# Graph network with two layers on one core: the old rows and their own apply product are added up beside layer 0

**Profiler page.** One profiled execution on the slowest core, in us unless ns is written; L12 is line 12 of the kernel. 1 busy time (PEld: TensorE's weight loads), 2 busy tenths in 40 slices (PEclk: granted clock), 3 DMA queues, 4 the chain that ended last, 5 costly groups with the idle time before them and its releaser, 6 DMA issues.

```text
span 8541.3 us, 114672 instructions
## 1 busy us (share of the span) xinstructions
PE 5242.9 (61%) x26549; PEld 4040.4 (47%) x26549; DVE 3571.2 (42%) x13889; ACT 1110.0 (13%) x1838; POOL 6178.8 (72%) x6510
## 2 busy tenths in 40 slices
PE   4887888888878888887844444444444444444444
PEld 3655656565556556555634333333333333333333
DVE  6344443333443443443444434333333333333336
ACT  2222222222222222222210000000000000000001
POOL 2777777777777777777657777777777777777773
PEclk9989989899988999999955555555555555555555
DMA  5333333333333333333332222222222222222222
GB/s 158 95 79 77 79 77 78 78 79 80 78 78 79 79 78 80 78 88 104 83 94 67 66 65 64 54 53 53 53 53 53 53 53 53 53 53 53 53 53 71
DMA packets 393173, 613.42 MB, mean 72 GB/s; under 512 B 171379, under 2 KB 248927, under 8 KB 392223
## 3 DMA queue, kind: packets, MB, share of 16 engines
q0 software_dynamic: 206336, 422.99, 19.3%
q1 hardware_dynamic: 186784, 189.85, 8.1%
HBM read 576.45 MB, written 35.92 MB: 72 GB/s over the span
## 4 chain that ended last, share of the span: by engine, by line
POOL 60%; issue 23%; PE 8%; DMA 5%; DVE 2%; POOLq 1%; SPq 1%; DVEq 0%; ACT 0%; ACTq 0%
POOL rows_ring L449 60%; PE bank L907 3%; DMA rows_ring<-p_table,idx 3%; PE bank L969 2%; DMA idx<-in_src_ring 2%; PE bank L966 1%; PE bank L904 1%; PE bank L1031 1%; POOLq L443 0%; DVE acc L629 0%; SPq L330 0%; DVE xq L629 0%; POOLq L445 0%; DVE acc L614 0%; DVE stat L597 0%
## 5 line engine op out<-in xcount | busy, mean ns | idle before, releaser
L449 POOL DMA_INDIRECT rows_ring<-p_table,idx x3224 | 3071.4, 953 | 1147.5 <-issue 1088.7
L780 DVE TENSOR_TENSOR acc<-acc,bank 128x128 f32 x6448 | 1834.1, 284 | 4833.6 <-PE bank L907 4818.1
L449 POOL DMA_INDIRECT rows_ring<-h_table,idx x3224 | 3054.4, 947 | 1026.7 <-issue 982.1
L907 PE MATMUL bank<-onehot,rows_ring 128*128 128x128 f32 x6448 | 1646.7, 436 | 2326.8 <-DMA rows_ring<-h_table,idx 2324.5
L907 PEld LDWEIGHTS bank<-onehot,rows_ring 128*128 128x128 f32 x6448 | 1415.6, 323 | 2557.2 <-issue 2313.8
L783 DVE TENSOR_SCALAR onehot<-iota,dloc,coef 128x128 f32<-128x128 f32 x6448 | 2339.1, 367 | 20.9 <-ACT coef L503 18.8
L907 PEld LDWEIGHTS bank<-wmat,work 128*128 128x128 f32 x7248 | 1098.6, 218 | 48.4 <-DVE acc L848 9.2
L907 PE MATMUL bank<-wmat,work 128*128 128x128 f32 x7248 | 1094.7, 302 | 11.4 <-DVE acc L848 9.8
L969 PE MATMUL bank<-work,we_sb 64*128 64x512 f32 x1612 | 983.3, 692 | 0.0
L966 PE MATMUL bank<-ident,rows_ring 128*128 128x128 f32 x3224 | 544.7, 294 | 645.4 <-DMA rows_ring<-p_table,idx 640.2
L907 PE MATMUL bank<-onehot,work 128*128 128x128 f32 x6448 | 936.0, 293 | 2.5 <-DVE onehot L783 2.4
(11 more groups left out here) (118 smaller groups left out, 839.4 us busy)
## 6 DMA issues: line engine op xcount, KB each, us to landing
work<-in_edge_t SPq DMA_DIRECT2D x403, 256.0 KB
rows_ring<-p_table,idx POOLq DMA_INDIRECT x3224
rows_ring<-h_table,idx POOLq DMA_INDIRECT x3224, 2.5
idx<-in_src_ring SPq DMA_DIRECT2D x404, 8.0 KB, 1.6
ht_rows<-rows_ring SPq DMA_DIRECT2D x25, 256.0 KB, 2.4
p_table<-rows_ring SPq DMA_DIRECT2D x25, 256.0 KB, 2.5
work<-ht_rows SPq DMA_DIRECT2D x25, 256.0 KB, 2.6
h_table<-work SPq DMA_DIRECT2D x25, 256.0 KB, 2.3
```

The source lines that it names most:

```text
L449: pool.indirect_dma_start(out=rows_ring[:, 16 * h + G * k + j, :], out_offset=None, in_=table[:, :], in_offset=bass.IndirectOffsetOnAxis(a ...
L780: dve.tensor_tensor(win, win, ps_agg[k % 2][:, j * P:(j + 1) * P], ALU.add).then_inc(added, 1)
L907: ins = pe.matmul(tiles(dst)[t], left[t], right[t] if isinstance(right, list) else right, start=bias is None and n == 0, stop=n == len(pai ...
```

**Timings so far.**

- median of 3 runs: 8544.93 us (8541.47 to 8547.64)
- the profiled execution's own time: 8543.12 us
- its span: 8541.3 us
- PE busy: 5242.9 us (61%)
- DVE busy: 3571.2 us (42%)
- ACT busy: 1110.0 us (13%)
- POOL busy: 6178.8 us (72%)
- chain that ended last: POOL 60%, issue 23%, PE 8%, DMA 5%, DVE 2%
- mean granted TensorE clock: 0.714

**Reference program.**

```python
h = relu(layernorm(x))
m = relu(concat([h[src], edge_attr_64], 1) @ W_msg_w.T + W_msg_b)
m = relu(m @ W_msg2_w.T + W_msg2_b)
h_neigh = segment_sum(m, dst) / maximum(segment_count(dst), 1)
x1 = x + concat([h, h_neigh], 1) @ W_apply_w.T + W_apply_b      # layer 0

h = relu(layernorm(x1))
alpha = segment_softmax(edge_weight, dst)
agg = normalize(segment_sum(alpha * h[src], dst))
comb = normalize(0.5 * (h @ W_self + b_self + agg @ W_nb + b_nb))
out = x1 + layernorm(comb) * gamma + beta                       # layer 1
```

**Patch.** A step of the softmax now comes every 4 bodies instead of every 8. In the 25 bodies from body 51 on, SyncE loads one batch of stored turned rows and one of `x` at the head of its body, TensorE makes the batch's own apply product at the end of its body, and VectorE adds it to `x` after its own. Since there is one buffer for the turned rows, SyncE waits ahead of each load for the addition of the batch before. Between the layers TensorE makes only the product of the sums, read straight from `acc`; the statistics are closed in five chunks, and ScalarE applies scale, bias and relu to each tile of a closed chunk. The weights of layer 1 are staged during layer 0 and turned after the fourth product.

```diff
-        def bodies(eng, body, between=()):
+        def bodies(eng, body, between=(), beside=None):
...
+            beside = beside or body
+            beside(PRE)
+            with eng.Fori(PRE + 1, PRE + NBATCH - 1) as i:
+                beside(i)
+            beside(PRE + NBATCH - 1)
+            with eng.Fori(PRE + NBATCH, NBODY) as i:
+                body(i)
...
-        STRIDE = 8
+        CHUNKS1 = [range(0, 6), range(6, 12), range(12, 18), range(18, 23), range(23, NBATCH)]
+
+        def columns(arr, chunk):
+            return arr[:, chunk[0] * G:(chunk[-1] + 1) * G]
+
+        STRIDE = 4
         at_step = [1 + STRIDE * (n + 1) for n in range(11)]
+        PRE = at_step[-1] + 6
...
+                c = i - PRE if isinstance(i, int) else None
+                if c is not None and 0 <= c < NBATCH:
+                    load_pre(c)
+                edges0(i)
+
+            def load_pre(c):
+                if later(c):
+                    sp.wait_ge(S["pre_added"], c)
+                sp.dma_start(ht_in, ht_rows[ds(c * P, P), :]).then_inc(S["ht_loaded"], 16)
+                if not isinstance(c, int) or c < NBATCH - 1:
+                    sp.dma_start(xq[:, ds(c * G, G), :], table_rows(x, c)).then_inc(S["x_reloaded"], 16)
+                else:
+                    sp.dma_start(xq[:, NTF - 1, :], x[(NTF - 1) * P:NTF * P, :]).then_inc(S["x_reloaded"], 16)
+                    sp.dma_start(xq[0:NREST, NTF, :], x[NTF * P:N, :]).then_inc(S["x_reloaded"], 16)
+
+            def edges0(i):
                 for h in range(2):
...
-            def reload_x():
-                sp.wait_ge(S["pad_zeroed"], 2)
-                for n in range(4):
-                    sp.dma_start(xq[:, parts[n]:parts[n + 1], :], tiled(x, parts[n], parts[n + 1])).then_inc(S["x_reloaded"], 16)
-                sp.dma_start(xq[0:NREST, NTF, :], x[NTF * P:N, :]).then_inc(S["x_reloaded"], 16)
...
+            def reuse_x():
+                sp.wait_ge(S["pad_zeroed"], 2)
+                stage_scalars(1)
+                loads0(PRE)
+
+            for stop, what in ((2, load_soft), (at_step[-1] + 1, lambda: store_scalars(1)), (PRE, reuse_x)):
                 with sp.Fori(at, stop) as i:
                     loads0(i)
                 at = stop
                 what()
-
-
-            def load_ht(c, h, i):
-                if later(c, 4):
-                    sp.wait_ge(S["x1_in_psum"], c - 3)
-                else:
-                    sp.wait_ge(S["m1t_in_psum"], NG)
-                sp.dma_start(ht_in[h], ht_rows[ds(c * P, P), :]).then_inc(S2["ht_loaded"][h], 16)
-
-            rounds(sp, load_ht, 4)
-            sp.wait_ge(S["sums0_added"], T)
-            stage_scalars(1)
+            with sp.Fori(PRE + 1, PRE + NBATCH - 1) as i:
+                load_pre(i - PRE)
+                edges0(i)
+            loads0(PRE + NBATCH - 1)
+            with sp.Fori(PRE + NBATCH, NBODY) as i:
+                edges0(i)
+            edges0(NBODY)
+            sp.wait_ge(S["m1t_in_psum"], NG)
             for h in range(2):
...
-                pool.wait_ge(S["x1_sums_copied"], c + 1)
+                pool.wait_ge(S["x1_in_psum"], c + 1)
...
-            copy_sums(S["x1_sums_copied"], S["x1_in_psum"])
             fill(1)
-            act.wait_ge(S["var1_ready"], 1)
-            act.activation(sc_a[:, :], var[:, :], ACT.Sqrt, bias=eps[:, :]).then_inc(S["root1_ready"], 1)
-
-            def table_h2(c, h, i):
-                act.wait_ge(S["normed1_ready"], c + 1)
-                if later(c, 4):
-                    act.wait_ge(S2["h2_stored"][h], 16 * i)
-                act.activation(h2_out[h], normed1[h % 2], ACT.Relu).then_inc(S["h2_ready"], 1)
-
-            rounds(act, table_h2, 4)
+
+            def scaled_rows(dst, src, c, func):
+                for t in range(G):
+                    at = c * G + t
+                    ins = act.activation(dst(t), src(t), func, bias=mean[:, at:at + 1], scale=sc_a[:, at:at + 1])
+                return ins
+
+            for n, chunk in enumerate(CHUNKS1):
+                act.wait_ge(S["var1_ready"], n + 1)
+                act.activation(columns(sc_a, chunk), columns(var, chunk), ACT.Sqrt, bias=eps[:, :], scale=1.0 / P).then_inc(S["root1_ready"], 1)
+                act.wait_ge(S["scale1_ready"], n + 1)
+                for c in chunk:
+                    h = c % 4
+                    if c >= 4:
+                        act.wait_ge(S2["h2_stored"][h], 16 * (c // 4))
+                    scaled_rows(lambda t: four(h2_out[h])[:, t, :], lambda t: xq[:, c * G + t, :], c, ACT.Relu).then_inc(S["h2_ready"], 1)
...
+            def layer0_and_pre(i):
+                c = i - PRE
+                layer0(i)
+                dve.wait_ge(S["pre_in_psum"], c + 1)
+                dve.wait_ge(S["x_reloaded"], 16 * c + (32 if isinstance(c, int) and c == NBATCH - 1 else 16))
+                dve.tensor_tensor(q_rows(c), q_rows(c), four(ps_z[0][:, :]), ALU.add).then_inc(S["pre_added"], 1)
...
-            bodies(dve, layer0, [*zip(at_step, steps), (at_step[-1] + 3, clear_last_tiles)])
-
-
-            dve.wait_ge(S["x_reloaded"], 80)
-
-            def x1(c, h, i):
+            bodies(dve, layer0, [*zip(at_step, steps), (at_step[-1] + 3, clear_last_tiles)], beside=layer0_and_pre)
+
+            def raw_stats(n, chunk):
+
+                me, se, mo, so = (stat6[:, chunk[0] * G:(chunk[-1] + 1) * G, j] for j in (1, 2, 4, 5))
+                mu, v = columns(mean, chunk), columns(var, chunk)
+                link(dve.tensor_tensor(mu, me, mo, ALU.subtract))
+                link(dve.scalar_tensor_tensor(v, mu, P / 4.0, mu, ALU.mult, ALU.mult))
+                link(dve.tensor_tensor(v, v, se, ALU.add))
+                return mu, v, me, mo, so
+
+            def x1_sum(c):
                 dve.wait_ge(S["x1_in_psum"], c + 1)
-                ins = dve.tensor_tensor(q_rows(c), q_rows(c), four(ps_z[h][:, :]), ALU.add)
+                rows4 = xq[:, c * G:c * G + G, :]
+                dve.tensor_tensor(rows4, rows4, four(ps_z[c % 2][:, :]), ALU.add).then_inc(S["x1_added"], 1)
+
+            def x1_scale(n, chunk):
+                r, mu = columns(sc_a, chunk), columns(mean, chunk)
+                dve.wait_ge(S["root1_ready"], n + 1)
+                link(dve.reciprocal(r, r))
+                dve.scalar_tensor_tensor(mu, mu, -0.5, r, ALU.mult, ALU.mult).then_inc(S["scale1_ready"], 1)
+
+            x1_sum(0)
+            for n, chunk in enumerate(CHUNKS1):
+                for c in chunk:
+                    if c + 1 < NBATCH:
+                        x1_sum(c + 1)
+                    dve.wait_ge(S["x1_added"], c + 1)
+                    for t in range(G):
+                        ins = dve.bn_stats(stat6[:, c * G + t, :], xq[:, c * G + t, :])
+                    if n and c == chunk[0]:
+                        x1_scale(n - 1, CHUNKS1[n - 1])
                 link(ins)
-                dve.sem_inc(S["x1_added"], 1)
-                row_stats(q_tile, c)
-
-            order.rounds(x1, 2)
-            link(dve.memset(keep[:, 2:3], 0.0))
-            mean_and_var()
-            dve.sem_inc(S["var1_ready"], 1)
-            dve.wait_ge(S["root1_ready"], 1)
-            link(dve.reciprocal(sc_a[:, :], sc_a[:, :]))
-
-            def norm1(c, h, i):
-                if later(c, 2):
-                    dve.wait_ge(S["h2_ready"], c - 1)
-                normalise(lambda t: four(normed1[h])[:, t, :], q_tile, c, sc_a).then_inc(S["normed1_ready"], 1)
-
-            pairs(dve, norm1)
+                mu, v, me, mo, so = raw_stats(n, chunk)
+                link(dve.tensor_tensor(mu, me, mo, ALU.add))
+                dve.tensor_tensor(v, v, so, ALU.add).then_inc(S["var1_ready"], 1)
+            x1_scale(n, chunk)
...
+            def layer0_and_pre(i):
+                c = i - PRE
+                layer0(i)
+                pe.wait_ge(S["ht_loaded"], 16 * c + 16)
+                if later(c):
+                    pe.wait_ge(S["pre_added"], c)
+                products(ps_z[0][:, :], [(tiles(ht_in), w["wa1"])], "b_apply").then_inc(S["pre_in_psum"], 1)
+
             between = {}
             for n, (step, back) in enumerate(((1, 0), (2, 1), (5, 0), (6, 1))):
                 between[at_step[step]] = lambda n=n, back=back: carry(3 + n, back)
-            bodies(pe, layer0, between)
-
-            def x1(c, h, i):
-                pe.wait_ge(S2["ht_loaded"][h], 16 * i + 16)
-                pe.wait_ge(S["x1_sums_copied"], c + 1)
-                if later(c, 2):
+            bodies(pe, layer0, between, beside=layer0_and_pre)
+
+            pe.wait_ge(S["sums0_added"], T)
+            pe.wait_ge(S["pre_added"], NBATCH)
+            for c in range(NBATCH):
+                if c == 4:
+                    fill(1)
+                if c >= 2:
                     pe.wait_ge(S["x1_added"], c - 1)
-                products(ps_z[h % 2][:, :], [(tiles(ht_in[h]), w["wa1"]), (tiles(sums_in[h % 2]), w["wa2"])], "b_apply").then_inc(S["x1_in_psum"], 1)
-
```

(27 more changed lines are left out.)

**Forecast.** GpSimd's gathers were taken to pace both layers. The span of 8545 us, plus 336 us of standstill in 24 bodies, minus 31 us between the layers, gave 8850 us, range 8780 to 8920 us.

**Effect.** The kernel now needs 3.1% more time.

The changed kernel takes 8813.14 us (median of 8 runs, 8809.78 to 8818.66) against 8546.66 us for the kernel before (8 runs): a ratio of 1.0314, with a 95% interval of 1.0303 to 1.0325. It is slower, by 266 us. Its profiled execution took 8818.37 us, with a span of 8816.5 us, 275.2 us above the span before.

The account below looks back on a forecast made before the run.

Parts of the forecast that it names:

- The main cause: Inside layer 0: SyncE's new wait for the previous batch's addition holds the index load, leaving GpSimd without indices, 336 us.
- The length of a pause: Head of a body in layer 0: GpSimd stands still about 14 us, in 24 bodies, 336 us.
- Addition, issues, landing and start: After a body's sums: addition 0.7 us, three DMA issues of about 0.4 us, index landing 1.6 us or more.
- The seam between the layers: From layer 0's last gather to layer 1's first: 110 us before, layer 1's gather to start about 31 us earlier.
- VectorE set the pace for all 25 batches: Between the layers: one addition and four statistics, 1.75 us a batch, 44 us for 25 batches.
- the last store and the gather's start: End of the stretch between the layers: 12 us, together with ScalarE's last tiles.
- TensorE's added product: TensorE's extra product per batch inside layer 0: hides in its idle time, adding nothing to the sum.

**Why the prediction was right, and where its terms were off.**

Forecast were 8850 us, with 8780 to 8920 us as the range, and the measured time is 8813.14 us. The direction, the cause and the range held, but some terms of the sum were off, and the time came within 37 us of the forecast partly by luck: errors cancelled in two terms.

- **The main cause: a wait put ahead of another load in SyncE's queue.** SyncE waits at the head of a body until VectorE has added the batch of the body before. This addition comes last in its body, behind that body's last gather, and the indices that GpSimd needs next are issued only after it. GpSimd, which paces layer 0, stood still for 13.3 us in 24 bodies, 312 us beyond its usual gaps. It is shown by three runs. With the index load issued ahead of the wait, and nothing else altered, the changed kernel took 8508.62 us in place of 8813.14 us. (The two times come from different sets of runs; the old kernel took 8554.25 us in the one and 8546.66 us in the other, so this makes up 8 us at most of the 305 us.) With nothing but such a wait put into the old kernel, ahead of the index load and for VectorE's last addition of the body before, it took 8802.16 us, 248 us above the old kernel's 8554.25 us. With the order kept, and in the changed kernel the batch's product and addition moved to the middle of the body, it took 8510.33 us. The Trainium skill bears on this in its page "DMA: Bandwidth & Descriptors", section "Anatomy of one DMA — SWDGE (gpsimd) path": DMA engines don't wait on semaphores, the issuing sequencer does so before it dispatches. The trace agrees: the index load was issued at 2802.95 us, 1.6 us after the addition ended at 2801.34 us, and landed 2.61 us later.
- **The length of a pause** was forecast as 14 us and measured 13.3 us, or 13.0 us beyond the gap that every gather has. It was put together from the end of layer 0 in the old kernel, where 10.2 us pass from the last gather's end to the point at which the sums are in. In the steady body the same way took 7.5 us, from 2793.15 to 2800.64 us: the rows landed 2.61 us after the gather's start and not 3.59 us, and from the start of the edge product to the end of the sums TensorE took 3.2 us and not 4.8 us. Addition, issues, landing and start, said to take about 3.5 us, took 5.8 us, since the index load lands in 2.61 us and the gather starts 0.9 us later. The two errors nearly cancel, which is luck. In the sum the term was 24 us too large (336 against 312 us).
- **The seam between the layers** was forecast to shrink by 31 us and shrank by 33.1 us, but two parts of that term were off and cancelled, by luck again. The prediction had VectorE set the pace for all 25 batches, with 1.75 us for each. VectorE needs 0.59 + 0.78 = 1.37 us for a batch, since four statistics in a row take 0.78 us. And ScalarE, said to need 12 us with the last store and the gather's start, is the slower engine: 19 tiles took 7.21 us, 0.38 us each, so 1.52 us for a batch of four. It falls behind, and the last 21.8 us before the last store, from 4581.03 to 4602.80 us, hang on it, while VectorE is through with its statistics at 4591.9 us. From 4581.03 us to the first gather of layer 1 at 4605.92 us it is 24.9 us, not 12 us.
- **Not seen: a pause that the old kernel had and that the change removed.** The old kernel loaded all of `x` again at one place in SyncE's queue, ahead of an index load. There GpSimd waited 14.2 us, as the trace of the kernel before shows (SyncE's queue: start us, us, issue; then GpSimd's gather with the idle time before it):

```profile
3921.41 17.81 SPq L341 DMA_DIRECT2D xq<-in_x  x4
3939.27 6.25 SPq L342 DMA_DIRECT2D xq<-in_x  x1
3946.00 0.36 SPq L317 DMA_DIRECT2D idx<-in_src_ring  x1
```

```profile
3951.28 0.94 POOL L449 DMA_INDIRECT rows_ring<-p_table,idx  x1 [14.24 <-DMA idx<-in_src_ring]
```

  It is the same queue and the same late index load, once, but with issues in front of it in place of a wait: SyncE was busy with five issues for 24 us. Loading `x` in 25 pieces removed it, 13.9 us beyond the usual gap. This is read from the traces; no run undid that load alone.
- **The sum, again, from what was measured:** 8541.3 us of span before + 312.6 (24 pauses) - 13.9 (the reload's pause) + 5.4 (two waits for indices behind softmax steps) + 4.1 (three gaps of 1.69 us in place of 0.31 us, each ahead of the second gather behind a pause) - 33.1 (seam) = 8816.4 us, and the span is 8816.5 us. In the two waits TensorE had stood still for 15.9 us in a softmax step, waiting for VectorE, and the index load stood in SyncE's queue behind edge loads that wait for TensorE. The old kernel has both waits too, of 2.42 us at 1204.71 us and 2.78 us at 2496.03 us; in the changed kernel they are 4.44 us at 726.48 us and 6.17 us at 1381.38 us. In the run with the index load first, which has the same steps, they are 0.97 and 3.45 us. What sets their length was not tested. The forecast had nothing for them, nor for the reload's pause.
- **What the added work costs by itself:** nothing that can be seen. In the run with the index load first, the last gather of layer 0 starts at 4211.08 us, 8.9 us earlier than in the old kernel, and the first of layer 1 at 4292.48 us, so its seam is 29.2 us shorter than the old one. The 8.9 us are 13.9 us less idle time ahead of the gathers of layer 0 (1133.6 against 1147.5 us), as much as the reload's pause, and 5.0 us more in the gathers themselves (3076.4 against 3071.4 us). From the start of layer 1 to the end it took 6.7 us longer than the old kernel (4217.4 against 4210.7 us), and its gathers there took 6.4 us longer (3060.8 against 3054.4 us). The added work is not what slows them: with the wait alone put into the old kernel they took as long, 3077.4 and 3061.9 us. A gather takes 947 ns in the median in all three experiments and 944 ns in the traces of the old and the changed kernel; why, no run shows. The ratio of the runs, 0.9946 (0.9929 to 0.9962), stands for 46 us, the spans of the two profiled executions for 31.4 us, or 42.8 us without the 11.4 us of the slower gathers.
- **TensorE's added product** was said to hide in idle time, and it did: with the index load issued first all 25 of them are made, and GpSimd has no wait over 0.3 us beside them.

**What to carry to other kernels.**

A queue that issues loads for several users makes each of them wait for every wait ahead of its own, so put the load that the pacing engine needs first, and ask of every wait ahead of it how old the event is by then. By its place alone an instruction may be harmless or cost over 3%: here the same loads, products and additions gave 8813 us with the awaited addition at the end of a body, and 8510 us with it in the middle. Look for a load that is needed by the pacing engine behind any long run of issues, too.

**What the runs showed of the hardware.**

- ScalarE took 478 ns (median) for a 128x128 float32 activation with scale and bias from memory, at a pace of 0.38 us in a row, where one over 128x512 without them took 597 ns. Cutting a batch into four tiles for a scale of their own makes it 1.52 us in place of 0.6 us. By the Trainium skill, page "ScalarE: Activation LUTs", section "What ACT_TABLE_LOAD costs", an activation takes 280 ns + 0.833 ns an element with one [128,1] pointer operand, 93 ns more for a second, and 93 ns less in a row: estimated from these figures 480 ns, and 387 ns in a row. The trace agrees with both, with 478 and 380 ns.
- Square roots and relus take turns five times between the layers of the changed kernel, and the trace has a single table load there, of 1283 ns (seam, 4540 to 4606 us: groups by line; busy us, mean ns, idle before):

```profile
L573 ACT ACTIVATE work<-xq,mean,sc_a 128x128 f32<-128x128 f32 x100 | 39.0, 480 | 4.1 <-DVE mean L848 4.1
...
L578 ACT ACT_TABLE_LOAD x1 | 1.3, 1283 | 0.0
```

- TensorE's granted clock in the batches' stretch fell from 0.90 to between 0.81 and 0.84 of full speed with the pauses, and stood at 0.93 with the index load first. With the wait alone put into the old kernel it was 0.84, too. In the changed kernel 53 us of a body hold the products that took 40 us before, so TensorE idles more: it was busy for 869 of the 1300 us from 2260 to 3560 us, against 1080 us in the old kernel. The clock fell in the two kernels with the pauses and in none of the others: with the product in the middle of the body it was 0.92.
